# Expert tiles of 128 rows in passes of four, and keys of the memory layer turned by transposes

**Profiler page.** One profiled execution on the slowest core, in us unless ns is written; L12 is line 12 of the kernel. 1 busy time (PEld: TensorE's weight loads), 2 busy tenths in 40 slices (PEclk: granted clock), 3 DMA queues, 4 the chain that ended last, 5 costly groups with the idle time before them and its releaser, 6 DMA issues. The chain is left out here.

```text
span 2069.8 us, 64350 instructions
## 1 busy us (share of the span) xinstructions
PE 1730.4 (84%) x26892; PEld 1032.7 (50%) x26892; DVE 1488.9 (72%) x2794; ACT 979.9 (47%) x1689; POOL 873.6 (42%) x875
## 2 busy tenths in 40 slices
PE   6999999997398569898999899888974795889976
PEld 2222222222288347676777677766752783333432
DVE  4888888882655488888888888888737462687874
ACT  3687887775011444444444444444331122656653
POOL 1444444430645175555555655555505351112110
PEclk7899999998599789999999999999996896999998
DMA  6930000002122100000000000000021221000000
GB/s 242 417 132 1 2 1 1 2 1 92 44 62 62 43 7 19 19 19 10 20 20 16 17 21 19 9 19 19 19 98 36 58 69 48 1 0 6 10 11 16
DMA packets 55433, 88.27 MB, mean 43 GB/s; under 512 B 10112, under 2 KB 42240, under 8 KB 54784
## 3 DMA queue, kind: packets, MB, share of 16 engines
q1 hardware_dynamic: 50048, 73.90, 10.2%
q0 software_dynamic: 5120, 10.53, 1.6%
HBM read 27.47 MB, written 46.43 MB: 36 GB/s over the span
## 5 line engine op out<-in xcount | busy, mean ns | idle before, releaser
L1088 DVE TENSOR_REDUCE work<-psum 128x1 f32<-128x512 f32 x512 | 325.5, 685 | 67.1 <-PE psum L926 54.5
L1019 ACT ACTIVATE work<-psum 128x512 f32<-128x512 f32 x512 | 277.7, 597 | 90.9 <-PE psum L937 78.7
L926 PE MATMUL psum<-work 32*128 32x512 bf16 x1024 | 197.3, 395 | 13.1 <-POOL work L868 6.0
L937 PE MATMUL psum<-work 32*128 32x512 bf16 x1024 | 199.3, 383 | 9.4 <-ACT work L1019 9.4
L1559 ACT ACTIVATE work<-psum 128x512 f32<-128x512 f32 x128 | 76.4, 597 | 250.1 <-PE psum L1318 249.9
L1670 POOL TENSOR_TENSOR work<-work,w 128x512 f32<-128x512 f32 x128 | 139.5, 1090 | 109.8 <-DVE work L1755 104.2
L1318 PE MATMUL psum<-xn,w 128*128 128x256 f32 x512 | 146.9, 411 | 32.1 <-DVE work L1759 24.3
L1680 POOL TENSOR_TENSOR work<-work 64x512 f32<-64x512 f32 x128 | 162.5, 1270 | 21.6 <-PE psum L1340 13.7
L2169 POOL DMA_INDIRECT moe_out<-work x96 | 98.2, 1023 | 118.0 <-DVE work L2384 98.2
L949 PE MATMUL psum<-work 128*32 128x512 f32 x1024 | 137.3, 608 | 4.9 <-ACT work L1019 4.9
L926 PEld LDWEIGHTS psum<-work 32*128 32x128 bf16 x1024 | 44.9, 92 | 191.6 <-DVE work L1088 114.7
(11 more groups left out here) (332 smaller groups left out, 3881.7 us busy)
## 6 DMA issues: line engine op xcount, KB each, us to landing
moe_in<-sq SPq DMA_DIRECT2D x64, 512.0 KB, 6.3
sq<-work SPq DMA_DIRECT2D x320, 32.0 KB
work<-expert_w SPq DMA_DIRECT2D x2, 4624.0 KB, 14.1
work<-moe_in SPq DMA_DIRECT2D x52, 129.0 KB, 2.3
rs<-moe_out SPq DMA_DIRECT2D x16, 256.0 KB, 4.5
w<-weights SPq DMA_DIRECT2D x1, 3440.0 KB, 13.1
x<-x_in SPq DMA_DIRECT2D x4, 512.0 KB, 5.4
out<-x SPq DMA_DIRECT2D x8, 256.0 KB, 2.0
```

What stands on the lines that cost most here:

```text
L926: mm = pe.matmul(bank_of("max", n), qop[rows(r), Q % QBUF, part, qt * P:(qt + 1) * P], kop[rows(r), Q // KV % 2, part, :], start=part == 0 ...
L937: mm = pe.matmul(bank_of("exp", n), kop[rows(r), Q // KV % 2, part, kt * P:(kt + 1) * P], qop[rows(r), Q % QBUF, part, :], start=part == 0 ...
L1019: act.activation(E[:, kt % 2, r, :], bank_of("exp", n), ACT.Exp).then_inc(exped, 1)
L1088: dve.tensor_reduce(mx[:, Q % 2, qt, r:r + 1], bank_of("max", n), AX.X, ALU.max).then_inc(maxed, 1)
```

**Timings so far.**

| | before |
|---|---|
| time, median of 3 | 2073.84 us (2069.57 to 2077.69) |
| profiled execution, time / span | 2071.66 / 2069.8 us |
| granted TensorE clock, mean | 0.931 of full speed |
| PE / PEld busy | 1730.4 us (84%) / 1032.7 us (50%) |
| DVE / ACT / POOL busy | 1488.9 (72%) / 979.9 (47%) / 873.6 us (42%) |
| read back of results, 16 x 256 KB | 4.5 us to landing, median |
| 900 to 1400 us (memory layer), per 100 us | PE about 89, DVE about 83, ACT about 43 us busy |

**Computes.**

```
# expert layer: two experts are scored per token, the one with the higher index gives the result
logits = x @ gate_w + gate_b;  topk_s, topk_i = top_k(softmax(logits), 2)
for i in range(8):
    wi = dispatch[:, i:i+1]
    y = relu(x * wi @ w1[i] + b1[i]) @ w2[i] + b2[i]      # 128 -> 512 -> 128
    out = where(wi > 0, y, out)
# memory layer: 16 heads of 64, segments of 32 tokens, scanned over the segments
sk = elu(kn_s) + 1
prev_v = (sk @ mem) / (sk @ z)
mem = mem + sk.T @ (v_s - prev_v)
z = z + sk.sum(axis=2)
```

**Change tried.** Tiles have 128 rows: 4096 / 128 + 8 = 40 tiles, four a pass, 10 passes. Each of the four has its own copy of an expert's weights; VectorE makes three of the copies and ScalarE the second tile's, which waits for the first addition. Activations are of 128 columns, so there are twice as many; ScalarE takes three quarters of them (half before). VectorE's register loads of the next experts move from the top of the pass to behind the ids. Two batches are read back at the end of the layer, the other six by the next layer's SyncE queue. In the memory layer the keys of both chunks are turned in one go, by full 128 x 128 transposes (four groups of four, in the unit's first half), and each group is copied out by two copies of half the partitions, into a place for each chunk.

```diff
+def read_results(sp, s, batches):
+    for b in batches:
+        sp.dma_start(s.rs[:, batch(b)].rearrange("p (n f) -> p n f", n=4),
+                     s.moe_out[SPARE + b * T:SPARE + b * T + T, :].rearrange("(n p) f -> p n f", p=P)).then_inc(s.read_back[b], 16)
...
     def _(sp):
+        read_results(sp, s, range(2, B))
...
-        def keys_turned(u, c, n):
-            bank = take("keys", u, c, n)
+        def keys_turned(u, n, st):
+            bank = take("keys", u, n, st)
             for k in range(4):
-                for st in range(2):
-                    a = 128 * st + 64 * c
-                    mm = pe.matmul(bank[half(st), P * k:P * k + P], skq[:, u % 2, KEY, 4 * n + k, a:a + 64], s.ident,
-                                   start=True, stop=True)
+                mm = pe.transpose(bank[:, P * k:P * k + P], skq[:, u % 2, KEY, 4 * n + k, 128 * st:128 * st + 128], s.ident)
             mm.then_inc(skt_ready, 1)
...
             keys_turned(u, 0, 0)
+            keys_turned(u, 0, 1)
             project(u + 1, 3)
-            keys_turned(u, 0, 1)
+            keys_turned(u, 1, 0)
             recall_queries(u, 0, (gram_kept, cnt(u, 2, 2)))
+            keys_turned(u, 1, 1)
...
-            if m + 1 < LAST:
-                keys_turned(u, 1, 0)
             inner_keys(u, 1)
...
-            if m + 1 < LAST:
-                keys_turned(u, 1, 1)
...
-            act.activation(skt[:, 512 * n:512 * n + 512], turn_bank("keys", u, c, n), ACT.Copy).then_inc(skt_kept, 1)
+            for c, counter in ((0, first_kept), (1, second_kept)):
+                if chunk(u, c) < LAST:
+                    act.activation(skt[half(st), c, 512 * n:512 * n + 512], turn_bank("keys", u, n, st)[half(c), :],
+                                   ACT.Copy).then_inc(counter, 1)
...
-R = 256
+R = 128
...
         for u in range(2):
-            sp.wait_ge(stored[u], TILES_MOE // 2 * 32)
-        for b in range(B):
-            sp.dma_start(s.rs[:, batch(b)].rearrange("p (n f) -> p n f", n=4),
-                         s.moe_out[SPARE + b * T:SPARE + b * T + T, :].rearrange("(n p) f -> p n f", p=P)).then_inc(s.read_back[b], 16)
+            sp.wait_ge(stored[u], QUADS * 32)
+        read_results(sp, s, range(2))
...
                 for c in range(MC):
-                    pe.matmul(s.bank(2 + 2 * u + c // 2)[:, c % 2 * R:(c % 2 + 1) * R], own[:, u, c * P:(c + 1) * P], xt[:, u, :],
-                              start=True, stop=True).then_inc(up_ready, 1)
+                    for m in range(2):
+                        pe.matmul(s.bank(2 + 2 * u + c // 2)[:, (c % 2 * 2 + m) * R:(c % 2 * 2 + m + 1) * R],
+                                  own[:, u, m, c * P:(c + 1) * P], xt[:, u, m, :], start=True, stop=True).then_inc(up_ready, 1)
...
+        def stage(expert, u, m):
+            act.activation(own[:, u, m, :], experts[:, bass.ds(expert, EXPERT)], ACT.Copy).then_inc(staged_act, 1)
...
+            for u, bank, chunks in ((0, 2, (0, 1)), (1, 4, (0, 1)), (1, 5, (2, 3))):
+                act.wait_ge(down_ready, ONE + quad * 2)
+                act.wait_ge(up_ready, ONE + quad * 16 + 4 * (bank - 1))
+                for c in chunks:
+                    for m in range(2):
+                        act.activation(h[:, u, c, m, :], s.bank(bank)[:, (c % 2 * 2 + m) * R:(c % 2 * 2 + m + 1) * R], ACT.Relu,
+                                       bias=own[:, u, m, B1 + c:B1 + c + 1]).then_inc(h_act, 1)
+            expert_next = expert_of(quad * 4 + 5)
+            act.wait_ge(out_ready, ONE + quad * 2 + 1)
+            stage(expert_next, 0, 1)
...
-            experts_next = [expert_of(t + (u + 2)) for u in range(2)]
...
+            dve.wait_ge(ids_kept, ONE + quad + 1)
+            dve.wait_ge(out_free, ONE + quad * 2)
+            dve.tensor_tensor(ids_i, ids, s.spare_rows.rearrange("p (n m) -> p n m", n=2), ALU.max).then_inc(ids_ready, 1)
+            dve.wait_ge(ids_ready, ONE + quad + 1)
+            keep_ids()
+            experts_next = {n: expert_of(t + (n + 4)) for n in (0, 2, 3)}
             for u in range(2):
...
+                dve.wait_ge(down_ready, ONE + quad * 2 + (u + 1))
+                dve.tensor_tensor(tile_out[:, u, :, :], s.bank(6 + u)[:, 0:2 * R].rearrange("p (m f) -> p m f", m=2),
+                                  own[:, u, :, B2:B2 + P], ALU.add).then_inc(out_ready, 1)
+                dve.wait_ge(out_ready, ONE + quad * 2 + (u + 1))
+                for m in range(1 + u):
+                    stage(experts_next[2 * u + m], u, m)
```

More of the change, by code:

```diff
@@ L1180, in infini_layer @@
     d_placed = sem("d_placed")
-    skt_ready, skt_kept, state_ready, state_kept = (
-        sem("skt_ready"), sem("skt_kept"), sem("state_ready"), sem("state_kept"))
+    skt_ready, first_kept, second_kept, state_ready, state_kept = (
+        sem("skt_ready"), sem("first_kept"), sem("second_kept"), sem("state_ready"), sem("state_kept"))
     q_ready, o_kept, ot_ready, ot_kept, out_ready, x_added = (
@@ L1198, in infini_layer @@
     D = f32(2 * 512).rearrange("p (i s n) -> p i s n", i=2, s=2)
-    skt = f32(CH * P)
+    skt = f32(2 * CH * P).rearrange("p (c n) -> p c n", c=2)
     state = f32(2 * CH * P).rearrange("p (s c n) -> p s c n", s=2, c=CH)
@@ L1250, in moves, with kept @@
         return ONE + u // 4 * (4 * 128 + 3 * 256) + u % 4 * 384 + (384 if c else 128)
+    def kept(u, c, n):
+        return (second_kept, cntp(u, 12, u % 4 * 4 + n)) if c else (first_kept, cnt(u, 4, n))
     def turn_order():
@@ L1255, in turn_order @@
         for u in range(UNITS):
-            ahead, more = u + 1 < UNITS, chunk(u, 1) < LAST
+            ahead = u + 1 < UNITS
             order += [("values", u + 1, 0)] if ahead else []
-            order += [("keys", u, 0, 0), ("keys", u, 0, 1)]
+            order += [("keys", u, n, st) for n in range(2) for st in range(2)]
             order += [("values", u + 1, 1)] if ahead else []
@@ L1261, in turn_order @@
             order += [("values", u + 1, 2)] if ahead else []
-            order += [("keys", u, 1, 0), ("keys", u, 1, 1)] if more else []
             order += [("values", u + 1, 3), ("densities", u + 1)] if ahead else []
@@ L1276, in given_back @@
         if what == "keys":
-            return skt_kept, cntp(u, 14, 2 * chunk(u, use[2]) + use[3] + 1)
+            return kept(u, 1 if chunk(u, 1) < LAST else 0, 2 * use[2] + use[3] + 1)
         if what == "out":
@@ L1435, in update_state @@
             m = chunk(u, c)
-            pe.wait_ge(skt_kept, cntp(u, 14, 2 * m + 2))
+            pe.wait_ge(*kept(u, c, 4))
             pe.wait_ge(moved, moves(u, c))
@@ L1445, in update_state @@
                         mm = pe.matmul(s.psum[half(e), KB + st, ID * k:ID * k + ID],
-                                       skt[half(st), P * k + 64 * e:P * k + 64 * e + 64], dch[half(st), a:a + ID],
+                                       skt[half(st), c, P * k + 64 * e:P * k + 64 * e + 64], dch[half(st), a:a + ID],
                                        start=k == 0, stop=False, skip_group_check=True)
@@ L1529, in closing_step @@
             recall_keys(u, 0)
-            keys_turned(u, 0, 0)
-            keys_turned(u, 0, 1)
+            for n in range(2):
+                for st in range(2):
+                    keys_turned(u, n, st)
             recall_queries(u, 0, (gram_kept, cnt(u, 2, 2)))
@@ L1575, in grams_kept, with keys_kept @@
                            ACT.Copy).then_inc(gram_kept, 1)
[L1577 to L1580, removed]
-            act.activation(skt[:, 512 * n:512 * n + 512], turn_bank("keys", u, c, n), ACT.Copy).then_inc(skt_kept, 1)
+        def keys_kept(u, n, st):
+            act.wait_ge(skt_ready, cnt(u, 4, 2 * n + st + 1))
+            act.wait_ge(state_ready, cntp(u, 7, chunk(u, 0)))
+            for c, counter in ((0, first_kept), (1, second_kept)):
+                if chunk(u, c) < LAST:
+                    act.activation(skt[half(st), c, 512 * n:512 * n + 512], turn_bank("keys", u, n, st)[half(c), :],
+                                   ACT.Copy).then_inc(counter, 1)
         def out_kept(u, c, st):
@@ L1614, in step @@
         def step(u):
-            more = chunk(u, 1) < LAST
             grams_kept(u, 0)
@@ L1621, in step @@
             keys_kept(u, 0, 0)
+            keys_kept(u, 0, 1)
             exponent(u + 1, 3)
-            keys_kept(u, 0, 1)
+            keys_kept(u, 1, 0)
+            keys_kept(u, 1, 1)
             exponent(u + 1, 4)
@@ L1632, in step @@
             values_kept(u + 1, 2)
-            if more:
-                keys_kept(u, 1, 0)
             if u + 2 < UNITS:
                 exponent(u + 2, 0)
-            if more:
-                keys_kept(u, 1, 1)
             values_kept(u + 1, 3)
@@ L1649, in closing_step @@
             softmax_exp(u, 1)
-            keys_kept(u, 0, 0)
-            keys_kept(u, 0, 1)
+            for n in range(2):
+                for st in range(2):
+                    keys_kept(u, n, st)
             second_half_placed(u)
@@ L1946 @@
```

(129 more changed lines are left out.)

**Outcome.** The kernel needs nearly the same time, 0.4% more.

The changed kernel took 2081.27 us (median of 20 runs, 2074.56 to 2091.87), the kernel before 2073.8 us in 20 runs beside it (2068.73 to 2080.78). The ratio is 1.004, with a 95% interval of 1.0027 to 1.0052: slower by 0.4%, where 2042 us (2012 to 2064) was predicted.

The account below looks back on a forecast made before the run. It took two nearly equal chains in the expert loop, TensorE's matmuls and GpSimd's scatter round, as the bound. Expert loops 16, read back 4 and memory layer 12 us sum to 32 us: 2042 us predicted, range 2012 to 2064 us.

Parts of the forecast that it names:

- the price of a load: Expert loop: three VectorE register loads between ids and addition, estimated at 0.3 us each, giving a pass of about 8.8 us.
- the round of scatter, landing, ids, addition and scatter: Expert loop: GpSimd's scatters come round in 7.83 us; the moved register loads stand in the middle of this round.
- The prediction's worst case: Expert loop: each load costs 0.90 us, passes take 10.5 us; with the memory layer's gain halved, about 2084 us.
- the prediction's 32: Expert loops: 10 passes instead of 12 at 8.0 us save 16 us per layer, 32 us, without a new wait.
- ScalarE's copy behind the addition: Expert loop: it replaces a VectorE copy ahead of the next matmuls and should about fit; no time was added.
- Reading back two batches instead of eight: End of each expert layer: may give 2 us a layer, 4 us, an estimate below the 4.5 us landing.
- The memory layer: Turning keys by transposes there saves at most 23 us of TensorE; half was counted, 12 us.

**Why the prediction was wrong.**

**The main cause.** The register loads, which fetch where the weights of the next tiles' experts lie, were moved to a place where VectorE's next instruction, the first addition of a pass, is what GpSimd's scatters and, through the copies of weights, TensorE wait for. There they cost 2.11 us a pass. Moved back to the top of the pass, with everything else of the change kept, the kernel takes 2048.9 us, 1.0% faster than before instead of 0.4% slower; without them it takes 2033.7 us; and the old kernel with nothing but this move takes 2108.9 us, 1.6% slower.

**The step that failed** is the price of a load. The prediction saw that the loads land on the round of scatter, landing, ids, addition and scatter, measured that round at 7.83 us, and added three loads at 0.3 us each, an estimate, for a pass of about 8.8 us. The path was right, and the term was mis-sized. The only row that bore on the price was 0.90 us of issue time before the first copies, which it took as an upper bound and cut to a third. The traces show 0.70 us each. With that price its sum for a pass comes out: 7.83 + 3 x 0.70 = 9.94 us, and the passes in which TensorE's clock stays up take 9.97 us (7.83 us is one of the shorter old passes; from their mean, 7.95 us, the sum is 10.05). Ten passes of that are 100 us, already more than the twelve old ones at 7.95 us, 95 us: what two passes fewer save is gone once a load costs 0.57 us (10 x (7.83 + 3 x 0.57) = 95). For the whole kernel the price alone moves the forecast by 3 x 0.4 x 20 = 24 us, from 2042 to 2066 us; the lower clock, the memory layer's smaller gain and a slower start of the loops, all told below, add some 7, 7 and 5 us, and the read back gained 3 us more than forecast: together about 2082 us, an estimate, where 2081 was measured. The prediction's worst case, each load at the full 0.90 us, gave 2084 us. That it came so near is in part luck: its price was too high, and it had no term for the clock or for the start of a loop.

The Trainium skill ("Advanced Engine Details and Errata", section Sequencer Loop) says that other engine instructions can be read and queued while a control instruction executes. Read as an overlap, that is not what happened here: the first addition uses none of the registers, and it still started only 2.11 us after the ids with three loads ahead of it and 1.38 us with two; without them it started at once. The measurement decides: here an instruction behind a load in the program waited for it.

**What it left out: the clock.** TensorE stands idle for 2.12 to 2.14 us before the matmuls up in about every second pass, nine times in the two loops. In eight of these passes they take 5.43 to 5.46 instead of 3.83 us; once, at 653.48 us, they take 3.83 us all the same. In the changed kernel's windows (PE busy and count, PEld, DVE, ACT, POOL, then the granted clock, DMA share, GB/s):

```profile
589.10:591.20 2.10, 0.00 (x0) 0.00 (x1) 1.66 (x4) 1.17 (x1) 0.72 (x1) 1.00 0.33 83
591.20:593.90 2.70, 2.70 (x15) 2.70 (x16) 1.46 (x2) 1.14 (x4) 2.09 (x3) 0.62 0.15 49
...
600.70:602.00 1.30, 0.00 (x1) 0.01 (x1) 1.16 (x3) 1.07 (x1) 0.73 (x1) 1.00 0.21 50
602.00:605.90 3.90, 3.90 (x35) 3.90 (x36) 2.58 (x6) 2.06 (x8) 2.98 (x4) 1.00 0.15 50
```

The granted clock falls to a mean of 0.62 after the longer gap (0.50, the lower of its two levels, from 592.2 to 594.9 us) and stays at 1.00 after the one of 1.30 us. A pass with the slowed matmuls takes 10.79 us, one without 9.97 us, and the mean is 10.33: this adds about 0.4 us a pass, 7 us in the two loops. It is a consequence of the loads: with the loads back at the top, or gone, TensorE's wait is 0.2 us, its clock in the matmuls up is 1.00 where it was read, and from the second pass on they take about 3.94 and 3.84 us.

**What held.** Without the loads the pass of four smaller tiles takes 8.05 us, where the old pass of two took 7.95: 512 rows cost the same, and ten passes instead of twelve give (12 x 7.95 - 10 x 8.05) x 2 = 30 us, the prediction's 32. ScalarE's copy behind the addition about fits, as predicted: with the loads moved or gone TensorE waits 0.2 us a pass for it, and cut to one column with the loads in place, it moved the pass by 0.1 us. Reading back two batches instead of eight at the end of a layer shortened the way from the last scatter to the next layer's first transposes by 2.6 and 4.0 us; 2 us each were predicted.

**The memory layer** was over-sized. The prediction counted 23 us of TensorE and half of it as time, 12 us; the kernel with that part alone takes 2068.5 us against 2073.3, 5 us less, with an interval of the ratio of 0.9954 to 0.9996. The work on TensorE did fall, by 12.7 us in ten units, but in the same stretch its projections wait 6.7 us more for VectorE. ScalarE's copies of half the partitions cost 588 ns each, as much as one of all of them (588 ns), and there are twice as many: 40.0 us instead of 20.0. That ScalarE therefore hands the exponentials to VectorE later is argued from the order, not measured by itself.

**A term it did not have: the start of a loop.** From the last scatter of tokens into the buffer to the first scatter of results the kernel before took 16.8 and 16.7 us in the two layers, the changed one 20.6 and 20.0 us. With the loads at the top it takes 19.4 and 18.9 us, without them 19.4 and 19.0. So the loads explain about 1.1 us in each layer; 2.2 to 2.6 us in each stay with the loads gone. With the memory layer's part alone the way is 16.8 us in both, so they belong to the other edits of the expert layer. In the first layer the time of the first scatter hardly shows this (580.1 and 580.5 us), because its tokens were scattered 3.3 us earlier.

**What stays open.** Which part of the smaller tiles makes the start slower was not taken apart. With the copy on ScalarE cut to one column the kernel took 2073.9 us, 7 us less than the changed kernel, of which its passes explain 2 us; the rest lies in layers that this cut does not touch, and its cause is not shown.

**What to carry to other kernels.**

A gap that an engine shows is not a free place for control work: ask whether the instruction right behind the gap is on the round that sets the pass, and put register loads where the next instruction has slack longer than the loads. When a small serial cost has only an upper bound in the profile, do not price it far below that bound without a row for it: here the sum at the bound gave 2084 us and was given little weight, and the sign hung on 0.3 against 0.7 us. And the unit that a busy engine's record names as its releaser can be the last link of a chain only; cutting ScalarE's copy, which TensorE named for 15.9 us of waits in a loop, moved the pass by 0.1 us.

**What the runs showed of the hardware.**

A register load on VectorE takes about 0.70 us of its instruction stream (2.11 us for three, 1.38 for two), and the profile shows it as idle time, with an engine that had long been done as the releaser in some passes. A pause of TensorE of 2.12 to 2.14 us was followed by the low clock level eight times of nine (granted clock 0.50 after the one shown; records of the 128-column matmul of up to 575 ns, median 275 ns), one of 1.3 us in the same loop was not, and neither were waits of 1.56 us in the old kernel with its loads moved (3.69 us for the matmuls up, as ever). The Trainium skill ("TensorE: Matmul & The Clock Gate", section What's actually happening) gives the clock two levels, 1.2 and 2.4 GHz; the two durations, 575 and 275 ns, agree with a factor of two. A ScalarE copy of 64 partitions x 512 takes as long as one of 128 x 512, 588 ns.
